# Both attentions of a decoder kernel: order of maxima, normalising, turns, values and norms' work

**Profile.** How to read it: one execution, slowest core, us unless ns; L and a number is a source line. 1 busy time by engine, 2 the same in 40 slices (tenths; PEclk the granted TensorE clock), 3 DMA queues, 4 the chain that set the end, 5 groups by cost and what they waited for, 6 DMA issues and landing times.

```text
span 218.7 us, 3457 instructions; the slowest of 8 cores (213.6 to 218.7 us)
## 1 busy us (share of the span) xinstructions
PE 193.9 (89%) x1268; PEld 149.9 (69%) x1270; DVE 151.4 (69%) x241; ACT 134.0 (61%) x321; POOL 112.8 (52%) x105
## 2 busy tenths in 40 slices
PE   8779996999899999999997999999579799779693
PEld 5456755898798788988886766688345587346461
DVE  3279379799969999999996559353696523963501
ACT  2464699882899999999974232532764232735051
POOL 0500079689987999999999325240000216250420
PEclk9889998599969999999999999999799999999999
DMA  4540799996130003000000000000000000000001
GB/s 129 158 149 2 139 252 315 327 357 238 48 99 0 1 10 137 1 3 0 0 3 0 0 0 0 4 0 0 0 3 1 0 0 3 0 0 0 3 0 48
DMA packets 2802, 13.30 MB, mean 61 GB/s; under 512 B 330, under 2 KB 994, under 8 KB 2530
## 3 DMA queue, kind: packets, MB, share of 16 engines
q1 hardware_dynamic: 2786, 13.09, 19.6%
HBM read 12.80 MB, written 0.29 MB: 60 GB/s over the span
## 4 chain that ended last, share of the span: by engine, by line
PE 51%; POOL 17%; DVE 12%; issue 9%; ACT 8%; DMA 2%; DVEq 0%; POOLq 0%
POOL ro_region L431 9%; PE ps L954 6%; PE ps L973 5%; POOL inject L419 5%; PE ps L828 2%; PE ps L800 2%; PE ps L1197 2%; PE ps L1266 2%; PE ps L844 2%; PE ps L1315 2%; DVE negm L1619 2%; PE ps L1048 2%; PE ps L1126 2%; DVE state L1444 2%; PE ps L840 2%
## 5 line engine op out<-in xcount | busy, mean ns | idle before, releaser
L431 POOL TENSOR_TENSOR ro_region<-state,b_region 128x1024 f32<-128x1024 f32 x20 | 47.4, 2386 | 1.4 <-PE ps L973 0.9
L629 ACT ACTIVATE soft_region<-delta_region,a_neg 128x255 f32<-128x255 f32 x96 | 40.3, 510 | 0.0
L954 PE MATMUL ps<-head_sb,inject 128*128 128x128 f32 x256 | 36.3, 287 | 2.3 <-DVE state L1444 1.7
L1444 DVE TENSOR_TENSOR_SCAN state<-soft_region,ps 128x1024 f32<-128x1024 f32 x16 | 35.9, 2272 | 1.9 <-PE ps L954 1.3
L954 PEld LDWEIGHTS ps<-head_sb,inject 128*128 128x128 f32 x256 | 30.9, 148 | 7.0 <-issue 4.6
L973 PE MATMUL ps<-head_sb,ro_region 128*128 128x128 f32 x256 | 34.4, 279 | 1.3 <-POOL ro_region L431 1.2
L973 PEld LDWEIGHTS ps<-head_sb,ro_region 128*128 128x128 f32 x256 | 29.3, 144 | 4.1 <-POOL ro_region L431 2.1
L482 POOL TENSOR_SCALAR ro_region<-x_sb,moments_sb,rstd_sb 128x256 f32<-128x256 f32 x5 | 6.1, 1218 | 38.3 <-ACT rstd_sb L655 38.1
L419 POOL TENSOR_SCALAR inject<-inproj_sb,bt 128x512 f32<-128x512 f32 x34 | 23.3, 702 | 0.1
L1444 DVE TENSOR_TENSOR_SCAN state<-b_region,ps 128x1024 f32<-128x1024 f32 (+1 forms) x9 | 18.4, 2041 | 2.2 <-issue 1.4
L560 ACT ACTIVATE inject<-inproj_sb,bt 128x512 f32<-128x512 f32 x28 | 18.8, 727 | 1.0 <-PE ps L954 1.0
(11 more groups left out here) (263 smaller groups left out, 359.9 us busy)
## 6 DMA issues: line engine op xcount, KB each, us to landing
layers_sb<-layers_dram SPq DMA_DIRECT2D x1, 4072.0 KB, 30.6
context_sb<-context_dram SPq DMA_DIRECT2D x1, 2517.0 KB, 18.9
b_region<-c_scratch SPq DMA_DIRECT2D x2, 768.0 KB, 7.1
inproj_sb<-inproj_dram SPq DMA_DIRECT2D x2, 512.0 KB, 6.0
b_region<-c_scratch SPq DMA_DIRECT2D x2, 512.0 KB, 5.7
proj_sb<-proj_dram SPq DMA_DIRECT2D x2, 256.0 KB, 4.8
b_region<-c_scratch SPq DMA_DIRECT2D x2, 256.0 KB, 4.4
rows<-rows_dram SPq DMA_DIRECT2D x1, 512.0 KB, 30.6
```

The source lines that it names most:

```text
L431: pool.tensor_tensor(chunks(readout[:, step % RO, :]), chunks(state[step % HBUF]), c_rows[:, n:n + 1, :].broadcast_to([P, CH, SEQ]), ALU.m ...
L629: last = act.activation(chunks(decay[step % DBUF])[:, c, lo:hi], chunks(delta[d])[:, c, lo:hi], ACT.Exp, scale=a_neg[:, d, at:at + 1])
L954: last = pe.transpose(INJECT[step % 2][:, c * SEQ + t * P:c * SEQ + (t + 1) * P], inject[:, step % INJ, t * DIN + c * P:t * DIN + (c + 1) ...
L1444: dve.tensor_tensor_scan(state[step % HBUF][:, lo:hi][:, way], decay[step % DBUF][:, lo:hi][:, way], INJECT[step % 2][:, lo:hi][:, way], 0 ...
```

**Old kernel.**

- time, median of 3 runs: 222.46 us (220.99, 222.46, 228.28)
- profiled execution: 220.62 us, its slowest core's span 218.7 us
- spans of the 8 cores: 213.6 to 218.7 us, granted clock 0.961 to 1.000
- TensorE, VectorE: 193.9 us (89%), 151.4 us (69%)
- ScalarE, GpSimd: 134.0 us (61%), 112.8 us (52%)
- chain that ended last: PE 51%, POOL 17%, DVE 12%, issue 9%, ACT 8%

**Task.**

```python
x = x + scan(layernorm(x))
x = x + xattn0(layernorm(x), ctx)
x = x + layernorm(x) @ (ternary(w) * mean(abs(w))).T

# the first attention of the change (8 heads, low-rank queries, keys, values)
h = layernorm(x)
c_q, c_kv = h @ W_DQ + b_DQ, h @ W_DKV + b_DKV
q = concat(c_q @ W_UQ + b_UQ, c_q @ W_QR + b_QR)
k = concat(c_kv @ W_UK + b_UK, h @ W_KR + b_KR)
x = x + softmax(q @ k.T / sqrt(160)) @ (c_kv @ W_UV + b_UV) @ W_O + b_O

# the second attention of the change (4 heads, 512 keys, masked context)
ln = layernorm(layernorm(x)) * g + b
q = ln @ Wq.T
k, v = split(concat(layernorm(ctx) @ Wkv.T, ln @ Wlkv.T))
scores = (rmsnorm(q) * qn / 8) @ (rmsnorm(k) * kn).T
x = x + softmax(where(mask, scores, -big)) @ v @ Wo.T + bo

x = x + gelu(layernorm(x) @ U1 @ V1 + b1) @ U2 @ V2 + b2
```

**Change tried.**

- First attention: the maxima of a quad come ahead of the normalising of the quad before, and GpSimd normalises quads 1 and 2 of the four. The first scores come ahead of the small products for the shifts.
- Second attention: the own keys' turn and all scores of heads 0 and 1 come ahead of the query norms; roots of the mean squares move from GpSimd to ScalarE; GpSimd also normalises one of the two rows of head 3; the last two turns of probabilities come ahead of all or half of the first values product, and the last values product comes ahead of the first half of the output product.
- Norms: VectorE normalises both tiles. The weight products on TensorE come in another order; the bias product has 32 columns per head instead of 128, followed by one product with a matrix of ones; some `keep_warm` calls are removed or altered.

Hunks that only declare tiles and semaphores, or restate waits, are left out.

```diff
                     pool.tensor_tensor(rstd[:, t:t + 1], var[:, t:t + 1], half_c[:, 0:1], ALU.pow).then_inc(s["rstd"], 1)
-                    if t == 0:
-                        normed(n)
...
-            def normed(n):
-                if n:
-                    pool.wait_ge(s["turned"], T * n)
-                pool.wait_ge(s["rstd"], T * n + 1)
-                pool.tensor_scalar(nrm[:, 0, :], x_sb[:, 0, :], moments[:, 0, 0:1], rstd[:, 0:1], ALU.subtract, ALU.mult).then_inc(s["normed_pool"], 1)
...
             def add_bias(n, name):
-                pool.wait_ge(s["normed_pool"], n + 1)
-                pool.wait_ge(s["normed"], n + 1)
+                pool.wait_ge(s["normed"], T * n + T)
                 pool.tensor_tensor(x_sb[:, :, :], x_sb[:, :, :], row(name).unsqueeze(1).broadcast_to([P, T, DM]), ALU.add).then_inc(s["x_biased"], 1)
...
-            def rms_root(k):
-                pool.wait_ge(s["ms"], k + 1)
-                pool.tensor_tensor(rms[:, k, :], ms[:, k, :], half_c[:, 0:4 * T], ALU.pow).then_inc(s["rms"], 1)
...
-            normed(0)
             pool.wait_ge(s["c_ms"], 1)
...
             add_bias(0, "bo0")
-            normed(1)
-            normed(2)
             pool.wait_ge(s["bias_folded"], 1)
             add_bias(2, "bo")
-            normed(3)
-            rms_root(0)
-            rms_root(1)
+            for quad in (1, 2):
+                pool.wait_ge(s["rinv"], quad + 1)
+                for r in range(4):
+                    p_row = pexp_of(quad)[:, r * SEQ:(r + 1) * SEQ]
+                    pool.tensor_scalar(p_row, p_row, rinv[:, r % 2, 2 * quad + r // 2:2 * quad + r // 2 + 1], 1.0, ALU.mult, ALU.mult).then_inc(s["p_normed_pool"], 1)
             add_bias(3, "bo1")
-            for head in range(H1 - 1):
+            for head in range(H1):
                 quad = PAIRS + head
                 pool.wait_ge(s["rinv"], quad + 1)
-                for t in range(T):
+                for t in range(T if head < H1 - 1 else 1):
                     p_row = pexp_of(quad)[:, t * 2 * SEQ:(t + 1) * 2 * SEQ]
...
             copy(k1_t[:, :, 0:SEQ], SPARE.rearrange("p (c k) -> p c k", c=2)).then_inc(s["k1c_t_saved"], 1)
-            act.wait_ge(s["fold_mm"], 2)
+            act.wait_ge(s["fold_mm"], 1)
             prod = BK[2][QROW:QROW + LAT + 1, 0:NH * (LAT + 1)].rearrange("p (h n) -> p h n", h=NH)
-            act.activation(fold_v[:, :, :].rearrange("p c n -> p (c n)"), BK[6], ACT.Copy).then_inc(s["fold_saved"], 1)
-            for t in range(T):
-                inverse_root(2, t)
-            turned(2)
             act.wait_ge(s["w_lat"], 4)
...
             act.activation(fold_q[QROW:QROW + LAT + 1, :, KEYW - 1:KEYW], prod[:, :, LAT:LAT + 1], ACT.Copy).then_inc(s["fold_saved"], 1)
+            for t in range(T):
+                inverse_root(2, t)
+            act.wait_ge(s["fold_mm"], 2)
+            act.activation(fold_v[:, :, :].rearrange("p c n -> p (c n)"), BK[6], ACT.Copy).then_inc(s["fold_saved"], 1)
+            act.wait_ge(s["fold_mm"], 3)
+            act.activation(bias_parts[:, :], BK[7][:, 0:DM], ACT.Copy, scale=1.0 / LAT).then_inc(s["fold_saved"], 1)
+            turned(2)
             act.wait_ge(s["kones"], 2)
...
+            def rms_root(k):
+                act.wait_ge(s["ms"], k + 1)
+                act.activation(rms[:, k, :], ms[:, k, :], ACT.Ln).then_inc(s["rms"], 1)
+                act.wait_ge(s["rms"], 2 * k + 1)
+                act.activation(rms[:, k, :], rms[:, k, :], ACT.Exp, scale=-0.5).then_inc(s["rms"], 1)
...
+            rms_root(0)
             act.wait_ge(s["q1_mm"], 1)
             act.activation(q1_sq[:, :, :].rearrange("p c n -> p (c n)"), BK[7], ACT.Square).then_inc(s["q_sq"], 1)
-            act.wait_ge(s["gamma_ready"], 1)
-            act.activation(q1_t[:, :, :].rearrange("p c n -> p (c n)"), BK[7], ACT.Copy, scale=gamma[:, 0:1]).then_inc(s["q1_saved"], 1)
-            act.wait_ge(s["v1l_mm"], 1)
-            act.activation(v1[:, 2, :], BK[4][:, SEQ:2 * SEQ], ACT.Copy).then_inc(s["v1l_act"], 1)
+            act.wait_ge(s["v1l_mm"], 2)
+            act.activation(v1[:, 2:4, :].rearrange("p t d -> p (t d)"), BK[5], ACT.Copy).then_inc(s["v1l_act"], 1)
             act.wait_ge(s["k1l_turned"], 1)
             act.activation(k1_t[:, 0, SEQ:2 * SEQ], BK[4][:, 0:SEQ], ACT.Copy).then_inc(s["k1l_act"], 1)
+            rms_root(1)
             exps(PAIRS, HEAD_BANKS[0], 2, 2 * SEQ)
...
             exps(PAIRS + 3, HEAD_BANKS[3], 2, 2 * SEQ)
+            quad_turned(PAIRS + 1)
             quad_turned(PAIRS + 2)
+            quad_turned(PAIRS + 3)
             heads_out(PAIRS + 1, BK[0])
-            quad_turned(PAIRS + 3)
             act.preload_act_table(ACT.Gelu_apprx_tanh)
...
-            for h in range(NH):
-                at = h % 4 * LAT
-                last = pe.matmul(BK[6][at:at + LAT, h // 4 * DM:(h // 4 + 1) * DM], uv_t[:, h, :], w_o[:, h, :], start=True, stop=True)
-            last.then_inc(s["fold_mm"], 1)
             pe.wait_ge(s["x_added"], 2 * T)
...
-            def bias_through(lo, hi):
...
-                for h in range(lo, hi):
-                    last = pe.matmul(BK[3][:, 0:DM], buv_rep[:, h, :], w_o[:, h, :], start=h == 0, stop=h == NH - 1)
-                return last
...
-            pe.wait_ge(s["w_lat"], 1)
-            bias_through(0, 1)
             pe.wait_ge(s["v1c_saved"], 1)
             turn(1)
-            bias_through(1, 2)
+            keep_warm(2, BK[3])
             pe.wait_ge(s["tern_ready"], 1)
...
-            bias_through(2, NH).then_inc(s["fold_mm"], 1)
+            for h in range(NH):
+                at = h % 4 * LAT
+                last = pe.matmul(BK[6][at:at + LAT, h // 4 * DM:(h // 4 + 1) * DM], uv_t[:, h, :], w_o[:, h, :], start=True, stop=True)
+            last.then_inc(s["fold_mm"], 1)
+            pe.wait_ge(s["w_lat"], 4)
             pe.wait_ge(s["k1c_t_saved"], 1)
-            keep_warm(4, BK[7])
+            for h in range(NH):
...
+                at = h % 4 * LAT
+                last = pe.matmul(BK[7][at:at + LAT, 0:DM], buv_rep[:, h, :], w_o[:, h, :], start=h < 4, stop=h >= 4)
+            last.then_inc(s["fold_mm"], 1)
             turn(2)
-            keep_warm(4, BK[7])
+            keep_warm(3, BK[2])
             pe.wait_ge(s["x_added"], 3 * T)
...
-            pe.wait_ge(s["bias_folded"], 1)
-            pe.wait_ge(s["w_lat"], 4)
             for t in range(T):
...
-            keep_warm(2, BK[0])
             pe.wait_ge(s["cq_saved"], 1)
...
+            pe.wait_ge(s["fold_saved"], 4)
+            pe.matmul(BK[3][:, DM:2 * DM], ones[:, :], bias_parts[:, :], start=True, stop=True).then_inc(s["fold_mm"], 1)
...
+            pe.wait_ge(s["kk_saved"], 1)
+            score(0)
             for t in range(T):
...
                 pe.matmul(BK[5][:, at:at + NH], cq[:, t * P:(t + 1) * P], fold_q[:, :, KEYW - 1], start=True, stop=True)
-            pe.wait_ge(s["kk_saved"], 1)
             for t in range(T):
...
             last.then_inc(s["ckvn_mm"], 1)
-            pe.wait_ge(s["x_added"], 3 * T)
-            score(0)
+            pe.wait_ge(s["bias_folded"], 1)
             score(1)
...
                 for c in range(2):
-                    last = pe.matmul(BK[4 + t][:, SEQ:2 * SEQ], x_t[:, c, t * P:(t + 1) * P], wlkv1[:, c, DM:2 * DM], start=c == 0, stop=c == 1)
+                    last = pe.matmul(BK[5][:, t * SEQ:(t + 1) * SEQ], x_t[:, c, t * P:(t + 1) * P], wlkv1[:, c, DM:2 * DM], start=c == 0, stop=c == 1)
                 last.then_inc(s["v1l_mm"], 1)
+            pe.wait_ge(s["k1l_normed"], 1)
+            turn_rows((BK[4], BK[6]), k_n).then_inc(s["k1l_turned"], 1)
+            pe.wait_ge(s["q1_saved"], 1)
+            score1((0, 1), 0, SEQ)
+            pe.wait_ge(s["k1l_act"], 1)
+            pe.wait_ge(s["k1l_dve"], 1)
+            score1((0, 1), SEQ, 2 * SEQ)
             pe.wait_ge(s["head_consts"], 4)
             pe.wait_ge(s["q_sq"], 1)
-            pe.wait_ge(s["q1_saved"], 1)
             for t in range(T):
...
             last.then_inc(s["qss_mm"], 1)
-            score1((0, 1), 0, SEQ)
-            pe.wait_ge(s["k1l_normed"], 1)
...
+            pe.wait_ge(s["ms"], 2)
             pe.wait_ge(s["v1l_act"], 1)
-            pe.wait_ge(s["v1l_dve"], 1)
-            turn_rows(BK[4:6], k_n).then_inc(s["k1l_turned"], 1)
-            keep_warm(2, BK[6])
-            pe.wait_ge(s["k1l_act"], 1)
-            score1((0, 1), SEQ, 2 * SEQ)
...
-            pe.wait_ge(s["ms"], 2)
-            pe.wait_ge(s["k1l_dve"], 1)
             mask_rows((2, 3))
...
-            def values1(pair):
...
-                for kc in range(4):
+            def values1(pair, lo, hi):
...
+                for kc in range(lo, hi):
                     for hh in range(2):
...
                                          turned_to(PAIRS + h)[:, kc * SEQ:(kc + 1) * SEQ], start=kc == 0, stop=kc == 3)
-                last.then_inc(s["pv_mm"], 1)
+                return last
...
```

(106 more changed lines are left out.)

**After the run.** Run time went down by 3.3%.

The changed kernel took 214.84 us (median of 4 runs, 213.33 to 215.01). Against the kernel before on the same chip the ratio is 0.9674, 95% interval 0.9582 to 0.9767: faster by 3.3%, some 7.2 us. Runs in which one die was disturbed are left out of that ratio. The profiled execution took 213.33 us, the span of its slowest core is 211.3 us.

A forecast was written before the change was run, and what follows sets the result against it. Behind the scans the kernel was taken as one serial chain of engine hand-overs, no engine saturated. Terms summed to 5.6 us, from 221.7 to 216.1 us; allowing for overlaps it said 216.7 us, range 213.8 to 219.8.

The forecast's parts named there:

- Weight products out of the way of the two norms' turns ahead of the first attention: Before the first attention: fold products move later, bias products shrink, so both norms' turns start when VectorE has normalised; 2.1 us.
- The bias products through 32 columns: Before the first attention: bias products shrink from 2.59 us in one piece to about 1.0 us, like the fold products.
- Two of four normalisings moved to GpSimd: First attention: the fourth maximum no longer waits behind a 1.14 us normalising; GpSimd takes 1.4 to 1.8 us; about 0.8 us won.
- The last values product 1.9 us earlier: Back of the second attention: first values product no longer wholly ahead of the last turn; last one about 1.9 us earlier.
- GpSimd's normalising in the last norm: Last norm: GpSimd's 1.22 us normalising leaves the chain for VectorE's 0.45 us; 0.85 us won.
- Terms put at little or left out: Little gain was expected at the second attention's front and in the norm before it; neither was given a size.
- the second attention's front: Second attention: maxima of heads 2 and 3 still wait for the query norms, so little is won; no size given.
- the norm ahead of it: Norm before the second attention: gains little, being held by its second tile; no size given.
- Overlaps eat some of it: Whole chain: overlaps between terms reduce the summed gain of 5.6 us, so 216.7 us was said instead of 216.1.
- The cut from 216.1 to 216.7 us: Whole time: the sum of terms gave 216.1 us; 216.7 us was told because overlaps eat some of the gain.
- The way to slower: First attention: GpSimd takes 1.22 us per 256-column row, about 7.5 us on the chain, ending near 224 us; slower by over 2%: 0.04.

**Why the prediction was right, and what it mis-sized.**

The main cause: the chain of hand-overs behind the scan became 6.45 us shorter, from 91.74 to 85.29 us on cores whose clock does not fall there, while the work stayed (VectorE is busy 151.4 us before and after). Undone one at a time in the changed kernel, the parts cost: TensorE's order at the end of the second attention 2.23 us, place and size of the weight products 2.03 us, VectorE normalising the first tile of the norms 1.46 us, the first attention's loop 1.01 us. Their sum of 6.73 us is near the whole because two things nearly cancel. Ahead of the first attention and at the back of the second the parts overlap, by about 1.0 us; and about 0.8 us came from pieces of the change that no run undid.

- Forecast: 5.6 us in sum, told as 216.7 us within 213.8 to 219.8; measured 214.84 us. The direction and each of the mechanisms held, and the gain was under-rated. By stretches it comes out as follows.
- Weight products out of the way of the two norms' turns ahead of the first attention, which VectorE's normalising then releases, 2.1 us: from the scan's output projection to the latent products 1.99 us were won (24.70 to 22.71). With the products alone put back 2.03 us are lost, with GpSimd's normalising alone put back 0.47 us of this stretch. So the gain needs both: the products had hidden GpSimd, and the forecast's one term held both steps. The bias products through 32 columns took 1.05 us, as estimated from the fold products.
- Two of four normalisings moved to GpSimd, 0.8 us: the first attention went from 18.88 to 17.90 us, and 1.01 us are lost with the old loop put back. GpSimd needed 1.84 us for four rows, just over the 1.4 to 1.8 us forecast, and it did not matter, because VectorE and ScalarE had work meanwhile. The order of the maxima needs the move: with the maxima ahead and VectorE normalising, that attention took 19.53 us, for 18.91 in the old order and 17.90 in the new. Whether the move needs the order no run shows.
- The last values product 1.9 us earlier, and 0.85 us for GpSimd's normalising in the last norm, 2.75 us in all: from the second attention's last scores to the feed-forward 2.59 us were won (21.76 to 19.17). Put back alone, TensorE's order costs 2.23 us, in three waits, and GpSimd's normalising 0.73 us. So the two terms overlap by 0.37 us.
- Terms put at little or left out, and this is where the forecast fell short: from the latent products to the first scores 0.40 us (there 0.68 us of small products moved behind the first scores and 0.22 us of unread products were dropped, against 0.53 us for the product with ones), the second attention's front 0.31 us, and the norm ahead of it 0.18 us. The last was said to gain little, being held by its second tile, and 0.17 us of it is lost with GpSimd's normalising put back. Together 0.89 us.
- "Overlaps eat some of it": the terms of the two stretches with overlaps came out 0.27 us short, less than the 0.89 us left out. The cut from 216.1 to 216.7 us went the wrong way.
- The clock: on the slowest core of the kernel before, TensorE's granted clock was 0.66 of full speed from 155 to 160 us, and the third scores of the first attention took 2.08 us at the lower level, 1.2 GHz, against 1.14 us on a core at 1.00, whose TensorE had waited the same 2.24 us. This made that core's chain 92.70 us, and the whole gain on it 7.41 us. The forecast took that core's rows at face value and did not look at the others; this part of the gain it did not foresee. Why the fall is gone is shown in part. With the old loop put back in the changed kernel the wait there stays at 1.28 us and no core falls. With the wait filled by 18 unread products in the kernel before, no core falls there either, but six fall later, and the time stays (ratio 1.0001, 0.9942 to 1.0061). With a wait of 2.61 us made by the maxima ahead alone, six cores fall again. So in the first attention the falls go with the long waits, in one profiled execution of each kernel. For the rest of the chain that does not hold: with three waits of 0.53 to 0.96 us put back at the end of the second attention no core fell, and with only the weight products put back four fell there, for one in the changed kernel. What picks the cores stays open.
- The Trainium skill, in "TensorE: Matmul & The Clock Gate", Part 1, says that the gate looks at activity in a window that runs free of the kernel, so that the place of a transition varies. The trace agrees, here between cores of one execution: the same instructions with the same wait of 2.24 us fell on the slowest core and not on another.
- The way to slower, GpSimd at 1.22 us a row of 256 columns: it took 0.46 us a row. In these traces the 1.22 us goes with the form that subtracts one operand per partition and multiplies by another, and 0.46 us with the form that multiplies by one such operand and by the constant 1, both of 256 columns.

**What to carry to other kernels.**

In a chain where no engine is full, put work that nobody waits for behind the next hand-over, and then look at what was hidden right under it: the wait that ends last can conceal a second one, as the weight products did GpSimd's normalising (0.47 us). Parts undone one at a time add up to the whole only where they do not overlap; compare stretch by stretch. Moving work to a slower engine can pay when the order on the faster one changes with it; here the new order without the move lost 0.6 us. Before summing, compare the same stretch on several cores, since one core's row may carry a fallen clock.

**What the runs showed of the hardware.**

- Filling one wait of TensorE with unread products kept its clock there, and on six cores it fell at a later wait instead: products of 1.17 us took 1.92 us, at a granted clock of 0.50 (1.2 GHz). In the kernel before, a fall cost 0.2 to 1.0 us in the first attention (19.11 to 19.84 us, for 18.88), and 1.62 us at the back of the second on two cores (23.39 for 21.77 us).
- VectorE and GpSimd hindered each other in one place after the change. The timelines of VectorE and GpSimd after, two like operations of VectorE in a row:

```profile
132.19 0.54 DVE L1568 TENSOR_SCALAR soft_region<-layers_sb,scales 128x512 f32<-128x512 f32 x1
132.64 1.50 DVE L1569 TENSOR_SCALAR soft_region<-layers_sb,scales 128x512 f32<-128x512 f32 x1
...
132.38 1.47 POOL L479 TENSOR_TENSOR x_sb<-x_sb,rows 128x512 f32<-128x512 f32 x1
```

The second took 0.96 us longer and ended 0.29 us after GpSimd's addition. It stands on the chain: the output product of the cross-attention starts at 134.61 us for 134.43 before, although its scores start 0.31 us earlier. The Trainium skill, in "SBUF — State Buffer", "SBUF: two separate sides", says that VectorE and GpSimd share a pair of ports as an exclusive lock: an operation of GpSimd, and one of VectorE in a two-port mode or with two inputs in SBUF, exclude each other, and whichever starts first holds the pair to its end. The trace agrees here, though no run moved the addition away. It does not agree everywhere: before the change the same two operations of VectorE took 0.54 us each from 132.52 us on, inside a power operation of GpSimd on 128x8 elements from 131.72 to 133.56 us that had started first.
- On ScalarE the logarithm and the exponential of 128x8 mean squares took 0.21 us each in the second attention; GpSimd's power of the same shape took 1.66 us before. The second attention's front still gained only 0.31 us: TensorE works through it with a single wait, of 0.40 us.
